# The two edge passes with added scores get a function of their own, with the scores and tile maxima one batch ahead

## The diff under test

`add_pass` is a copy of `edge_pass` for the kind "add". Its differences: `score_rows` and `tile_maxima` of batch c+1 run in step c; `expand_keys` runs two batches ahead; scores and `tops` have two buffers; the scores are transposed into another PSUM bank (`ps_c`); the ring of rows is 5 deep in L3a (4 in L3b, as before), the ring of one-hots 4; the sums are spread singly between the links of the chain; the guest's matmuls come in two parts; some PE matmuls are R wide in place of 128.

```diff
-    RING = LAG + 2
+    HRING = LAG + 2
+    RING = LAG + 3 if not guest else HRING
+    BANKS = 3 if guest else 5
-    AHEAD = 1                       (kind "add")
+    AHEAD = 2
+    TURN = KEYS + 3 * R
...
 def score_rows(n, c, ring_turn):    # waits only; the arithmetic is as before
     dve.wait_ge(gathered[c % RING], ...)
     dve.wait_ge(expanded, n * 2 + 2)
-    if c >= 1: dve.wait_ge(factored, n); dve.wait_ge(lowered, n)
+    if c >= 2: dve.wait_ge(factored, n - 1)
...
 def rescale(n, c, r):
     dve.wait_ge(factored, n + LAG if c + LAG <= NB else NB)
+    dve.wait_ge(expanded, 2 * min(n + LAG + 2, NB))
...
 def step(n, c, ring_turn, wall_turn):                    # vector
     share(units, c - 1)
-    if new: score_rows(n, c, ring_turn)
-    if old: r = <buckets>; rescale(m, d, r); merge(m, d, r, (0,))
-    if new: tile_maxima(n, c, wall_turn)
-    hot_columns(n + 1, ...)
-    if LAG == 2 and 1 <= c <= NB: weigh(n - 1, c - 1)
-    if new: chain_maxima(n, c)
-    if old: merge(m, d, r, (1, 2))
-    if new: widen(n, c)
-    if old: merge(m, d, r, (3, 4))
-    if new: lower(n, c)
-    if old: merge(m, d, r, (5, 6, 7))
+    if old: r = <buckets>
+    if new: chain_maxima(n, c)
+    if old: rescale(m, d, r); merge(m, d, r, (0,))
+    if more: score_rows(n + 1, c + 1, (c + 1) // RING)
+    if old: merge(m, d, r, (1,))
+    if new: widen(n, c)
+    if LAG == 2 and 1 <= c <= NB: weigh(n - 1, c - 1)
+    if old: merge(m, d, r, (2,))
+    if more: tile_maxima(n + 1, c + 1, (c + 1) // 2)
+    if c + AHEAD < NB: hot_columns(n + AHEAD, c + AHEAD, (c + AHEAD) // 2)
+    if old: merge(m, d, r, (3,))
+    if new: lower(n, c)
+    if old: merge(m, d, r, (4, 5, 6, 7))
...
 def expand_keys(n, c, r, j):
     pe.wait_ge(columns_hot, n + 1)
-    if c: pe.wait_ge(scored, n)
+    if c: pe.wait_ge(scored, n); pe.wait_ge(maxed, n)
 def turn_scores(n, c):
     pe.wait_ge(scored, n + 1)
-    nc.tensor.transpose(ps_a[:, 0:P], score_all[:], kit.ident[:])
+    nc.tensor.transpose(ps_c[0:R, TURN:TURN + P], score(c), kit.ident[:])
 def row_maxima(n, c):
     pe.wait_ge(maxed, n + 1)
+    if c: pe.wait_ge(listed, n)
 def spread_factor(n, c):
     pe.wait_ge(fell, n + 1)
     if c >= LAG: pe.wait_ge(rescaled, n - (LAG - 1))
+    if c + 1 < NB: pe.wait_ge(maxed, n + 2)
...
 def step(n, c, ring_turn, wall_turn):                    # tensor
-    add(*range(BANKS))
-    share(units, c)
-    if new: turn_scores(n, c); row_maxima(n, c)
-    add(BANKS)
-    if more: expand_keys(n + 1, c + 1, r, 0); expand_keys(n + 1, c + 1, r, 1)
-    if new: column_maxima(n, c)
-    add(BANKS + 1, BANKS + 2)
-    if new: turn_back(n, c); spread_factor(n, c)
-    add(*range(BANKS + 3, SB))
+    add(0, 1)
+    if new: column_maxima(n, c)
+    add(2)
+    share_part(units, c, True)
+    if more: turn_scores(n + 1, c + 1)
+    add(3)
+    if new: turn_back(n, c)
+    add(4)
+    if new: spread_factor(n, c)
+    if c + 2 < NB: expand_keys(n + 2, c + 2, r, 0); expand_keys(n + 2, c + 2, r, 1)
+    if more: row_maxima(n + 1, c + 1)
+    add(5)
+    share_part(units, c, False)
+    add(6, 7)
...
 def attend(kit, name, j, heads, src, order, table, acc, guest=None):
-        edge_pass(kit, f"{name}_edges", "add", order, table, s_parts, heads, V - 1, acc, guest)
+        add_pass(kit, f"{name}_edges", order, table, s_parts, heads, V - 1, acc, guest)
```

360 lines of the change are left out of this document (added).

## The program it belongs to

```python
def gat_layer(x, src, dst, W, a_src, a_dst, bias, heads, out_ch):
    n = x.shape[0]
    xW = (x @ W).reshape(n, heads, out_ch)
    alpha_s = jnp.sum(xW * a_src, axis=-1)
    alpha_d = jnp.sum(xW * a_dst, axis=-1)
    e = jax.nn.leaky_relu(alpha_s[src] + alpha_d[dst], SLOPE)   # SLOPE = 0.2
    m = jax.ops.segment_max(e, dst, num_segments=n)
    w = jnp.exp(e - m[dst])
    z = jax.ops.segment_sum(w, dst, num_segments=n)
    alpha = w / z[dst]
    out = jax.ops.segment_sum(xW[src] * alpha[:, :, None], dst, num_segments=n)
    return out.reshape(n, heads * out_ch) + bias
```

## Where the time went without the edit

| | us |
|---|---|
| measured, median of 3 | 7250.21 |
| profiled execution, its own time | 7236.88 |
| its span | 7235.1 |
| L3a: start of the first gather, the first sum, the last sum | 5135.2, 5166.6, 5776.4 |
| L3b: start of the first gather, the first sum, the last sum | 5916.4, 5952.8, 6666.3 |
| PE busy, DVE busy, ACT busy, POOL busy in the span | 5405.4, 3964.8, 2834.1, 3202.5 |

### Profiler output for the unedited kernel

The page is one execution under the profiler, slowest core; times in us unless marked ns, Lnnn a source line. Parts: engine busy times, 40 slices in busy tenths (PEclk is TensorE's granted clock), DMA queues, the critical chain, the costliest instruction groups (busy, mean ns, idle before and its releaser), DMA issues. The chain is left out here.

```text
span 7235.1 us, 85686 instructions
## 1 busy us (share of the span) xinstructions
PE 5405.4 (75%) x20926; PEld 3433.2 (47%) x20926; DVE 3964.8 (55%) x9487; ACT 2834.1 (39%) x7825; POOL 3202.5 (44%) x3209
## 2 busy tenths in 40 slices
PE   4453687779987888768866787998688749997496
PEld 2331455435545565534445543545466535564253
DVE  8984577532137999844354334223777776556301
ACT  5652599412213444201134431222366616554010
POOL 3775577455626666300057721000477525553201
PEclk9999667778988878789988897998666667986597
DMA  4453222101115555300133311000344423333122
GB/s 129 135 156 95 55 56 56 26 29 29 29 36 165 159 159 160 86 14 8 30 92 104 105 30 43 37 33 0 99 117 114 100 76 97 96 99 74 77 91 72
DMA packets 268959, 572.89 MB, mean 79 GB/s; under 512 B 85630, under 2 KB 134706, under 8 KB 261810
## 3 DMA queue, kind: packets, MB, share of 16 engines
q0 software_dynamic: 134496, 314.63, 17.6%
q1 hardware_dynamic: 134098, 254.09, 11.0%
HBM read 519.26 MB, written 49.19 MB: 79 GB/s over the span
## 5 line engine op out<-in xcount | busy, mean ns | idle before, releaser
L1291 POOL DMA_INDIRECT L_edges_rows<-scratch_L_kv,L_edges_index x416 | 520.6, 1251 | 351.6 <-PE L_edges_ps_sum L1567 180.0
L1291 POOL DMA_INDIRECT L3a_edges_rows<-scratch_L3a,L3a_edges_index x416 | 456.9, 1098 | 410.0 <-DMA L3a_edges_last<-order_dst_last 259.1
L1291 POOL DMA_INDIRECT L3b_edges_rows<-scratch_L3b,L3b_edges_index x416 | 400.3, 962 | 393.9 <-PE L3b_edges_ps_sum L1567 227.0
L499 POOL DMA_INDIRECT scratch_by_dst<-dst_record,dst_dest x400 | 439.9, 1100 | 226.6 <-issue 121.6
L676 POOL DMA_INDIRECT L_edges_rows<-scratch_L,L_edges_index x416 | 398.8, 959 | 270.4 <-SPq L660 143.9
L1764 POOL TENSOR_TENSOR L_norm_fold<-L_norm_square 128x400 f32<-128x400 f32 x64 | 66.5, 1039 | 983.8 <-ACT L_norm_square L1773 983.8
L518 POOL DMA_INDIRECT scratch_by_src<-src_record,src_dest x400 | 383.9, 960 | 223.9 <-issue 103.0
L1291 POOL DMA_INDIRECT L_edges_rows<-scratch_L,L_edges_index x416 | 400.9, 964 | 184.5 <-issue 126.5
L2410 DVE TENSOR_TENSOR L_experts_gated_h<-L_experts_hidden,L_experts_share_rows 128x800 f32<-128x800 f32 x112 | 111.1, 992 | 580.8 <-ACT L_experts_hidden L2400 560.0
L1432 DVE TENSOR_TENSOR L_acc<-L_edges_ps_sum,L_acc 128x264 f32 (+1 forms) x832 | 360.1, 433 | 108.0 <-DVE L_acc L1432 74.5
L2400 ACT ACTIVATE L_experts_hidden<-L_experts_ps_h,L_eb_sb 128x400 f32<-128x400 f32 x320 | 190.1, 594 | 577.8 <-PE L_experts_ps_h L2362 577.8
(11 more groups left out here) (773 smaller groups left out, 12727.9 us busy)
## 6 DMA issues: line engine op xcount, KB each, us to landing
x<-scratch_dst_key_rows SPq DMA_DIRECT2D x50, 512.0 KB, 4.8
x<-scratch_src_key_rows SPq DMA_DIRECT2D x50, 512.0 KB, 5.0
L_experts_w<-in_L_w SPq DMA_DIRECT2D x16, 1024.0 KB
L_edges_rows<-scratch_L,L_edges_index POOLq DMA_INDIRECT x832
L_edges_lo_rows<-order_src_lo_rows SPq DMA_DIRECT2D x52, 256.0 KB
L3a_edges_lo_rows<-order_dst_lo_rows SPq DMA_DIRECT2D x52, 256.0 KB
L3b_edges_lo_rows<-order_dst_lo_rows SPq DMA_DIRECT2D x52, 256.0 KB
x<-scratch_dst_lo_rows SPq DMA_DIRECT2D x50, 256.0 KB, 3.7
```

The source lines that it names most:

```text
L499: pool.indirect_dma_start(order["table"], bass.IndirectOffsetOnAxis(order["dest"][:, t:t + 1], 0), order["record"][:, t, :], None).then_in ...
L1291: pool.indirect_dma_start(rows[:, n % RING, k, 0:RW], None, row_table, bass.IndirectOffsetOnAxis(index[:, t:t + 1].bitcast(U32), 0)).then_ ...
```

## A guess before measuring

The prediction took a PE-DVE loop to pace L3a and PE's own work nearly to bound L3b. It summed 7250 - 30 (L3a) + 0 (L3b) = 7220, likeliest 7222 us, range 7165 to 7290.

## On the chip

New time over old: 1.0036, so close to no change.

The kernel after takes 7278.82 us (median of 8 runs, 7275.17 to 7287.06), the kernel before in the same comparison 7253.01 us (8 runs, 7248.52 to 7261.93). The ratio is 1.0036, with a 95% interval of 1.0025 to 1.0047: some 26 us slower, where 28 us less was forecast. The profiled execution after took 7278.82 us, its span is 7277.1 us. The profiled execution before was one of its quicker ones (7236.88 us), so the two traces lie 41.9 us apart where the medians lie 26 apart: what the traces say of a pass is some us too large or too small against the medians.

What follows compares the result with a forecast made beforehand.

Steps and rivals of the forecast that it cites:

- I count 0 in L3b: In L3b, PE's 52.8 us wait for the tops set against a new chain wait and an earlier-needed gather: 0 us gained.
- PE's own work nearly bounds that pass: In L3b, PE is busy 219.3 of 240 us at clock 0.93, work that stays.
- a lost wait of 52.8 us for the tile maxima: In L3b, PE's wait for the tops, 52.8 us, the only wait there to be had.
- a new wait for the carried chain: In L3b, PE newly waits for the chain after the last merge; no separate size given.
- a later gather: In L3b, a gather needed one step earlier with the same ring of 4; POOL already waits 227.0 us for free slots.
- 30 us gained in L3a: In L3a, about 60 us at most from taking half the PE-DVE loop off the step, part coming back: 30 us gained.
- DVE's wait for the transposed scores, 58.8 us: In L3a, DVE no longer stands for the transposed scores, 58.8 us, overlapping in part with PE's 50.4 us for the tops.
- half the old one: In L3a, at the low clock, DVE gets a new wait of about half the old one.
- the other side: Whole kernel slower: 7250 + 52 = 7302 us in the strongest case; chance of slower 0.26.
- The mechanism that was named for that side: In both passes, waits on next batch's tile maxima and late gathers cost 0.5 us per step net, over 104 steps.

Runs made afterwards that it cites:

- the run with both edits: Kernel after, with the guest whole after sum 2 and the next batch's carried chain between the merges of sums 4 and 5: 7140.74 us, ratio 0.9856.

## Afterwards

### Why the prediction was wrong

**The main cause.** The change makes the kernel 26 us slower because in the second pass (L3b) it puts the second half of the guest's matmuls (a dense MLP, shared out over the steps) between sums 5 and 6 of the eight sums of a step. The last merge hangs on sums 6 and 7, and behind it on DVE the carried chain (the maxima that are carried from batch to batch), and so do the gathers that wait for a free slot. While PE works at the guest, DVE idles (3.69 us in one step of the trace; in the pass its wait before merges went from 59.2 to 256.2 us), and when the sums are done at last, PE waits for the carried chain (79.7 us in the pass) and for the scores (24.6). PE's idle time in the pass went from 94.2 to 149.8 us, and the pass from 749.9 to 790.7.

Three runs show it. With nothing changed but the order of these two, the guest's half behind sums 6 and 7, the pass took 718.2 us and the kernel 7209.2 (before: 7247.28 beside it). With the guest whole behind sum 2, where the kernel before has it, and all else of the change kept, the pass took 720.2 us and the kernel 7215.46 (before: 7248.7 beside it). With L3b alone put back into its old order the kernel took 7244.18 us, level with the same 7248.7. So in the traces of L3b the rest of the change gives 29.7 us (749.9 to 720.2), and moving half of the guest from behind sum 2 to between sums 5 and 6 costs 70.5 (720.2 to 790.7).

Two things about how it costs. The guest behind sum 2 also stands ahead of sums 6 and 7, and PE's wait for the carried chain is nearly the same there (75.1 us), so "ahead of the last sums" alone isn't the harm; behind sum 2 the guest covers PE's wait for the scores (7.0 us in place of 24.6), and sums 5 to 7 follow one another. And only 29.8 of the 70.5 us are idle time on PE: 40.7 are busy time, for the same matmuls, at a granted clock of 0.79 in place of 0.84.

**"I count 0 in L3b" is the step that failed.** The prediction held that PE's own work nearly bounds that pass and stays as it is, weighed a lost wait of 52.8 us for the tile maxima against a new wait for the carried chain and a later gather, and called it even. Both new waits came (PE 79.7 us for the chain, DVE 45.3 us for rows), and of the old one 13.2 us are left. The sum was off by 41 us because the guest's split was in the diff and not in the sum: the guest was taken as work that PE has to do anyway, wherever it stands. That holds neither for the pass (70.5 us) nor for PE's own busy time (640.9 us, and 600.2 with the guest whole). Nor does PE's own work bound the pass: with the guest whole behind sum 2 and the carried chain begun earlier it took 684.2 us. The guest, for which no link of the step's loop waits, is a cover for waits, and half of it was moved from where it covered to where it delayed. Nor was 0 right for the rest of the change: without that move the pass gained 29.7 us.

**The new waits were named rightly, but not by their weight.** Moving the chain's start on DVE ahead of the last three merges took PE's wait for it away, from 79.7 to 1.0 us in the pass, and L3b still took 805.8 us, 15.1 more. With the guest whole in front the same move took the pass from 720.2 to 684.2 us. So the total of a wait was not what it cost: other waits stood behind it. Leaving out the last two gathers of each batch (from the fifth on), which took DVE's wait for rows from 45.3 to 6.9 us and the traffic of these gathers with it, gave 41.1 us of the 790.7.

**The late gather can be read in the trace.** In one step of the kernel after, GpSimd (POOL) starts the last gather of the batch at 6313.05 us of the timeline, as soon as the sum that frees its slot is done:

```profile
6313.05 0.95 POOL L1260 DMA_INDIRECT L3b_edges_rows<-scratch_L3b,L3b_edges_index  x1 [0.30 <-PE L3b_edges_ps_sum L1465]
```

and DVE, waiting for rows, starts its score at 6315.88, 2.83 us after that start and 1.88 after its end. The Trainium skill, page "DMA: Bandwidth & Descriptors", section "Anatomy of one DMA — SWDGE (gpsimd) path", gives a DMA of GpSimd a fixed cost of about 2.0 us, most of it the wait for the confirmation that the last byte has landed; the trace, 2.83 us with 0.95 us of issuing in it, agrees in kind. In this step the slot comes free only at sum 7, and the scores are wanted one step sooner than in the kernel before, so DVE waited 1.10 us of these 2.83.

**"30 us gained in L3a", the first pass without a guest, was mis-sized: it measured 4 us lost in the two traces.** DVE's wait for the transposed scores, 58.8 us, is gone, as said. The new wait, before the merges of sums 5 to 7, was put at half the old one and measures 134.6 us; PE waits 61.6 us for the next batch's tile maxima before it spreads the factor, more than the 50.4 us that it waited for the maxima before. The order of the merges and the carried chain decides here: with the chain begun ahead of the last three merges, where DVE had idled for sum 5, the pass took 615.2 us, with the wait before merges (over the whole pass) down from 137.5 to 47.1 us, though PE's wait for the tile maxima was longer still (80.3 us). That is 26.0 us less than before, and 29.7 in the run with both edits (611.5). So the gain of some 30 us was there, behind another order of two lines.

**The range and the other side.** The measured 7278.82 us lies within 7165 to 7290, on the side that was given 26 chances in 100. The mechanism that was named for that side, late maxima and late gathers at 0.5 us per step in both passes, is not what made the time: in L3b PE waits 13.2 us for the next batch's tile maxima, the gathers are worth 41.1 us at most, and the place of the guest, at 70.5 us, was not named. The loss came at 40.8 / 52 = 0.8 us per step in one pass and next to nothing in the other, and that the time still lies in the range on this side is luck.

**Open.** How PE's 600 to 667 us of busy time in L3b, for the same 2640 matmuls in six kernels with the new order, divides between the clock and the way in which overlapping matmuls are counted; and how much of the 41.1 us with fewer gathers is lateness and how much is the missing traffic.

### What to carry to other kernels

When an engine works through a fixed order, work for which no one waits belongs where the engine would wait itself: here behind sum 2, ahead of the transpose of late scores (720.2 us), or behind the last sum, ahead of the carried chain (718.2 us). It doesn't belong where another engine stands idle for what comes next and the engine itself has no wait to cover, as between sums 5 and 6 (790.7 us). Before moving a link of a loop one turn ahead, ask what the turn's last instruction releases and how long that stretch is on the other engines; the engine must have that much other work right behind it. And a wait that is large in the profile may be worth nothing until the one behind it is gone, so an edit that disappoints alone can be worth trying again on top of another: in L3b the early chain cost 15.1 us alone and gave 36.0 with the guest whole behind sum 2.

### What was not expected of the hardware

The same matmuls cost PE more when they came in two pieces per step. The guest's 128 matmuls on `xn`, of the kernel after (mean ns of one is the number behind the busy time):

```profile
L1059 PE MATMUL L3b_edges_mlp_ps<-xn,L3b_edges_mlp_L_m 128*128 128x400 f32 x128 | 61.8, 616 | 0.0
```

and with the guest whole in front:

```profile
L1059 PE MATMUL L3b_edges_mlp_ps<-xn,L3b_edges_mlp_L_m 128*128 128x400 f32 x128 | 49.2, 507 | 0.0
```

With the halves split otherwise (the second behind sum 7) the mean is 636 ns, and in the kernel before, with the guest whole, 514. All of the guest's dense matmuls of this line (384) took 167.0 us in the kernel after and 142.5 with the guest whole. The shortest on `xn` is 499 ns and the longest 874 in each of the two kernels shown, and the granted clock goes with it: in the kernel after, a group of four took 2.87 us from 6134.08 on and 1.51 us from 6142.62 on, and the windows within them have PEclk 0.50 and 1.00 (1.2 and 2.4 GHz):

```profile
6134.10:6136.90 2.80, 2.80 (x6) 1.48 (x5) 0.43 (x1) 1.40 (x4) 0.94 (x1) 0.50 0.19 56
6142.60:6144.10 1.50, 1.50 (x6) 0.89 (x5) 0.25 (x2) 1.12 (x3) 1.20 (x2) 1.00 0.42 105
```

The slow group is the second half of its step; PE had waited 1.86 us for the scores at 6128.58. The pass's granted clock was 0.79, and 0.84 with the guest whole, so more of the matmuls ran at the lower level. The Trainium skill, page "TensorE: Matmul & The Clock Gate", section "Part 1: The HAM clock gate", has these two levels and ties them to how busy PE has been; the trace agrees so far that idle time on PE and clock moved together here (149.8 us at 0.79, 120.0 at 0.84). But it isn't a rule for passes: with the second half behind sum 7 the clock was 0.80 and the idle time 95.7 us, and the pass was as short, 718.2 us.
